# Single-block teams at the start of the second pass, and a written-out order of its last blocks, in a graph-and-experts kernel

**Trace summary.** One profiled execution on the slowest core, in us unless ns is written; L12 is line 12 of the kernel. 1 busy time (PEld: TensorE's weight loads), 2 busy tenths in 40 slices (PEclk: granted clock), 3 DMA queues, 4 the chain that ended last, 5 costly groups with the idle time before them and its releaser, 6 DMA issues.

```text
span 428.7 us, 6817 instructions
## 1 busy us (share of the span) xinstructions
PE 368.3 (86%) x2350; PEld 233.7 (55%) x2350; DVE 308.5 (72%) x768; ACT 253.8 (59%) x564; POOL 269.0 (63%) x311
## 2 busy tenths in 40 slices
PE   5879988999999999986754936999999999898764
PEld 4545544555565666644322614767675757564541
DVE  5787837857686997937648774989897888864621
ACT  5868644331115757894957467877868686662210
POOL 5843557777777887777778877787777777200000
PEclk9999989899999999999695996999999999998986
DMA  7801138777777656698665567777677777300100
GB/s 237 297 2 50 69 110 249 223 239 246 230 233 238 185 162 196 198 276 314 193 185 162 165 180 199 220 214 208 215 210 213 214 214 223 110 24 26 50 26 24
DMA packets 32450, 75.37 MB, mean 176 GB/s; under 512 B 10888, under 2 KB 10888, under 8 KB 32416
## 3 DMA queue, kind: packets, MB, share of 16 engines
q0 software_dynamic: 17920, 58.73, 47.0%
q1 hardware_dynamic: 14496, 16.20, 10.9%
HBM read 66.53 MB, written 8.39 MB: 175 GB/s over the span
## 4 chain that ended last, share of the span: by engine, by line
POOL 36%; PE 35%; issue 12%; DVE 6%; ACT 6%; DMA 3%; SPq 1%; POOLq 0%; ACTq 0%; DVEq 0%
POOL rows L480 36%; PE bank L1074 18%; PE bank L1188 8%; PE bank L1145 5%; DMA acc<-in_x_dram 2%; PE bank L1108 1%; DMA rows<-h_dram,at_i 1%; ACT wg_in L680 1%; ACT xn L525 1%; ACT junk L515 1%; DVE sharedT L1006 1%; ACT junk L517 1%; PE bank L1276 1%; ACT ratio_rows L570 1%; DVE wgT L767 1%
## 5 line engine op out<-in xcount | busy, mean ns | idle before, releaser
L480 POOL DMA_INDIRECT rows<-h_dram,at_i x224 | 241.1, 1076 | 74.8 <-issue 67.4
L1188 PE MATMUL bank<-rows,wsel 128*128 128x512 f16 x448 | 122.7, 393 | 11.1 <-DVE rows L875 7.1
L570 ACT ACTIVATE ratio_rows<-rows,ratio 128x512 f16<-128x512 f16 x128 | 81.5, 711 | 28.5 <-DMA rows<-h_dram,at_i 28.4
L1188 PEld LDWEIGHTS bank<-rows,wsel 128*128 128x128 f16 x448 | 60.6, 138 | 51.4 <-issue 14.2
L1074 PE MATMUL bank<-w2s,sharedT 128*128 128x512 f16 x192 | 47.4, 400 | 5.4 <-DVE sharedT L1006 5.4
L1074 PE MATMUL bank<-wgT,xnT 128*128 128x512 f16 x192 | 47.0, 397 | 2.2 <-DVE xnT L780 2.1
L875 DVE TENSOR_TENSOR rows<-rows,ratio_rows 128x2048 f16<-128x2048 f16 x32 | 39.0, 1219 | 10.2 <-ACT ratio_rows L570 10.1
L1145 PE MATMUL bank<-sort_tiles 128*128 128x192 f16 (+1 forms) x256 | 45.1, 341 | 1.1 <-DVE sort_tiles L811 1.1
L1074 PE MATMUL bank<-xnT,w1s 128*128 128x256 f16 (+1 forms) x432 | 45.1, 268 | 0.0
L1074 PEld LDWEIGHTS bank<-xnT,w1s 128*128 128x128 f16 x432 | 40.0, 102 | 5.3
L1145 PEld LDWEIGHTS bank<-sort_tiles 128*128 128x128 f16 x256 | 29.1, 116 | 13.7 <-DVE sort_tiles L811 1.9
(11 more groups left out here) (167 smaller groups left out, 535.6 us busy)
## 6 DMA issues: line engine op xcount, KB each, us to landing
out_dram<-result SPq DMA_DIRECT2D x16, 256.0 KB, 3.6
rows<-h_dram,at_i POOLq DMA_INDIRECT x224, 3.9
acc<-in_x_dram SPq DMA_DIRECT2D x3, 1024.0 KB, 9.2
h_dram<-result SPq DMA_DIRECT2D x8, 256.0 KB, 3.9
h_dram<-sharedT SPq DMA_DIRECT2D x7, 256.0 KB, 3.8
acc<-in_x_dram SPq DMA_DIRECT2D x2, 512.0 KB, 4.1
wg_in<-in_L_gnn_weight_dram SPq DMA_DIRECT2D x1, 1024.0 KB, 7.2
sort_tiles<-in_L_ffn_W_dram SPq DMA_DIRECT2D x4, 256.0 KB, 6.6
```

The source lines that it names most:

```text
L480: g.indirect_dma_start(row_tile(n, t), None, h_dram[0:EARLY * P if c == ONE else N, :], bass.IndirectOffsetOnAxis(ap=at_i[c][:, b, t:t + 1 ...
L570: last = nc.scalar.activation(ratio_rows[:, k % 2, t, :], row_tile(n, sub * TI + t)[:, 0:D], ACT.Copy, scale=ratio[c][:, b, sub * TI + t:s ...
L1188: last = nc.tensor.matmul(out_ap, left, right, start=(first and t == 0 and i == 0), stop=(t == m - 1 and i == len(terms) - 1))
```

**Old kernel.**

- time, median of 3 runs (lowest to highest): 434.56 us (430.64 to 434.98)
- the profiled execution's own time, its span: 430.45 us, 428.7 us
- PE (TensorE matmuls) busy: 368.3 us, 86%
- DVE (VectorE) busy: 308.5 us, 72%
- ACT (ScalarE) busy: 253.8 us, 59%
- POOL (GpSimd) busy: 269.0 us, 63%
- mean granted TensorE clock: 0.947
- the chain that ended last: POOL 36%, PE 35%, issue 12%, DVE 6%, ACT 6%, DMA 3%

**Computes.**

```python
N, D, E = 2048, 512, 32768         # nodes, features, edges; dst is sorted
x = x + gnn(layernorm(x), W, src, dst, edge_weight)
x = x + ffn(layernorm(x))

def gnn(x, weight, row, col, vals):
    h = einsum('nf,ef->ne', x, weight)
    return segment_sum(vals[:, None] * h[col], row, num_segments=N)

def ffn(x):                        # 8 experts, hidden size 64, the 2 best per token
    scores = softmax(x @ Wg + bg)
    top, idx = top_k(scores, 2);  top = top / sum(top)
    combine = sum(one_hot(idx, 8) * top[..., None], axis=1)
    h = gelu(einsum('td,edf->etf', x, W1) + b1)
    return einsum('te,etd->td', combine, einsum('etf,efd->etd', h, W2) + b2)
```

**Modification.** The first two blocks of the second pass become teams of one. For the first three periods (`FILL`) TensorE's order is turned round: spread, transposes, gates, up product and down product stand in front of the messages of the period's own team; ScalarE and VectorE get an order to match, with the normalisation of a single block right behind its sum. The rows of the first block are multiplied and folded during the last block of the first pass, in front of its sum's addition. Both halves of the weights W1 and W2 are split before the loop or in its first period. The first three gathers of the second pass wait for each ring slot's own last use. Periods 3 to 8 keep the old order. From the last block's messages on, the order of all three engines is written out, and the up product of the last team goes into the two banks of the messages' sums. The steps of a period are now small functions (`token_hi`, `team_hi`, `gate_tanh`, `normalised`, `copy_shares`, `gelu` on ScalarE; `token_low`, `share_product`, `team_low`, `two_best`, `make_shares`, `scale_and_shift` on VectorE), with the same instructions in them as before.

```diff
@@ -65,8 +65,9 @@
 
-PERIODS = len(TEAMS) + 2
+TEAMS = ((0,), (1,)) + tuple((b, b + 1) for b in range(2, NB - 2, 2)) + ((NB - 2,), (NB - 1,))
+FILL = 3
+TAIL = len(TEAMS) - 1
 TW = 2 * P
 GROUPS = ((0, 2), (2, 4), (4, 8), (8, 12), (12, 16))
...
                 return b - RING[ONE] + 1
-            return (14, 15, 16)[b] if b < RING[TWO] else NB + b - RING[TWO] + 1
+            return NB + b - RING[TWO] + 1
...
+        def up_bank(q, i):
+
+            return bank[(SUM_BANK[TWO] if q == TAIL else UP)[i]]
...
-                wait(g, sums_done, slots_free(n))
+                if c == ONE or b >= RING[c]:
+                    wait(g, sums_done, slots_free(n))
                 for t in range(GT[c]):
+                    if c == TWO and b < RING[c]:
+                        g.wait_ge(sums_done, NB - RING[ONE] + (r * GT[c] + t) // GT[ONE] + 1)
                     g.indirect_dma_start(row_tile(n, t), None, h_dram[0:EARLY * P if c == ONE else N, :],
                                          bass.IndirectOffsetOnAxis(ap=at_i[c][:, b, t:t + 1], axis=0))\
...
+                if u == NB - 1:
+                    split_hi(s_small, 96, gws[:, 0, :, :], gw_in[:, :, :])
+                    split_hi(s_small, 96, b2s[:, :], b2_in[:, :])
+                    a.wait_ge(ratio_made, 1)
+                    a.wait_ge(hot_used, STEPS - 2)
+                    for sub in range(2):
+                        times_ratio(NB, sub)
                 for s in steps_in(u - 1):
                     if s % GT[HOT] == GT[HOT] - 1:
                         hot_high(s // GT[HOT])
-                if u == NB - 1:
-                    split_hi(s_small, 96, gws[:, 0, :, :], gw_in[:, :, :])
-                    split_hi(s_small, 96, b2s[:, :], b2_in[:, :])
...
-            a.wait_ge(ratio_made, 1)
-            for sub in range(2):
-                times_ratio(NB, sub)
             split_hi(s_w1, 16 * KD, w1s[:, 0, :, :], w1_in)
-
-            times_ratio(NB + 1, 0)
-
-            for q in range(PERIODS):
-                now, last, past, then = team(q), team(q - 1), team(q - 2), team(q + 1)
-                for i, b in enumerate(last):
+            split_hi(s_w2, 16, w2s[:, 0, :, :], w2_in)
...
+            for q in range(FILL):
+                now, then = team(q), team(q + 1)
+                token_hi(q - 1)
+                team_hi(q - 2)
+                gate_tanh(q - 1)
+                gelu(q - 1)
+                copy_shares(q - 1)
...
+                centred_squares(now[0])
+                if len(now) == 1:
+                    normalised(q)
+                times_ratio(NB + then[0], 0)
+                times_ratio(NB + then[0], 1)
+                if len(now) == 2:
+                    centred_squares(now[1])
+                    normalised(q)
+                if len(then) == 2:
+                    times_ratio(NB + then[1], 0)
...
+                if u == NB - 1:
+                    for sub in range(2):
+                        fold(NB, sub)
                 add_messages(u)
...
-            for sub in range(2):
-                fold(NB, sub)
+            split_low(3, w1s[:, 1, :, :], w1_in, w1s[:, 0, :, :])
...
+            select(NB + 1)
+            for q in range(FILL):
+                now, past, then = team(q), team(q - 2), team(q + 1)
+                token_low(q - 1)
+                share_product(q - 2)
+                team_low(q - 2)
+                two_best(q - 1)
+                make_shares(q - 1)
+                if past:
+                    finish(past[0])
+                if len(now) == 2:
+                    fold(NB + now[1], 0)
+                add_and_mean(now[0])
+                if len(now) == 2:
+                    fold(NB + now[1], 1)
+                    select_next(now[0])
+                else:
+                    scale_and_shift(q)
+                    select_next(now[0])
+                fold(NB + then[0], 0)
+                if len(now) == 2:
+                    add_and_mean(now[1])
+                    scale_and_shift(q)
+                    select_next(now[1])
+                fold(NB + then[0], 1)
                 if q == 0:
-                    split_low(3, w1s[:, 1, :, :], w1_in, w1s[:, 0, :, :])
                     split_low(4, w2s[:, 1, :, :], w2_in, w2s[:, 0, :, :])
...
+            finish(NB - 5)
+            share_product(TAIL - 2)
+            token_low(TAIL - 1)
+            add_and_mean(NB - 1)
+            team_low(TAIL - 2)
+            two_best(TAIL - 1)
+            scale_and_shift(TAIL)
+            make_shares(TAIL - 1)
+            finish(NB - 4)
+            token_low(TAIL)
+            finish(NB - 3)
+            two_best(TAIL)
+            share_product(TAIL - 1)
+            make_shares(TAIL)
+            team_low(TAIL - 1)
+            share_product(TAIL)
+            finish(NB - 2)
+            team_low(TAIL)
+            finish(NB - 1)
...
+            for q in range(FILL):
                 now, last, past = team(q), team(q - 1), team(q - 2)
-                if now:
-                    messages_of(now[0], 0)
                 if past:
                     spread_shares(q - 2)
-                for i, b in enumerate(last):
-                    transpose_block(i, b)
-                if now:
-                    messages_of(now[0], 1)
+                if last:
+                    transpose_team(q - 1)
+                    gates(q - 1)
+                    up_product(q - 1)
+                if past:
+                    down_product(q - 2, 0, past[0])
+                messages_of(now[0], 0)
+                if last:
+                    transpose_shares(q - 1)
+                messages_of(now[0], 1)
                 if len(now) == 2:
                     messages_of(now[1], 0)
-                if last:
-                    gates(q - 1)
-                if past and now:
-                    down_product(q - 2, 0, past[0])
+                    messages_of(now[1], 1)
...
+            messages_of(NB - 1, 0)
+            spread_shares(TAIL - 2)
+            transpose_team(TAIL - 1)
+            messages_of(NB - 1, 1)
+            gates(TAIL - 1)
+            up_product(TAIL - 1)
+            down_product(TAIL - 2, 0, NB - 4)
+            transpose_team(TAIL)
+            transpose_shares(TAIL - 1)
+            down_product(TAIL - 2, 1, NB - 3)
+            gates(TAIL)
+            spread_shares(TAIL - 1)
+            up_product(TAIL)
+            down_product(TAIL - 1, 0, NB - 2)
+            transpose_shares(TAIL)
+            spread_shares(TAIL)
+            down_product(TAIL, 0, NB - 1)
```

More of the change, by code:

```diff
@@ L631, in centred_squares, with token_hi @@
                                      accum_out=squares[:, b:b + 1]).then_inc(squares2_made, 1)
[L633 to L635 removed]
             split_hi(s_w1, 16 * KD, w1s[:, 0, :, :], w1_in)
[L638 to L642 removed]
+            split_hi(s_w2, 16, w2s[:, 0, :, :], w2_in)
+            def token_hi(q):
+                for i, b in enumerate(team(q)):
                     a.wait_ge(yT_moved, b + 1)
@@ L645, in _, with team_hi, gate_tanh @@
                                          ACT.Copy, scale=SC_X).then_inc(yT_hi, 1)
-                if past:
-                    width = len(past) * P
-                    a.wait_ge(shared_made, q - 1)
+            def team_hi(q):
+                if team(q):
+                    width = len(TEAMS[q]) * P
+                    a.wait_ge(shared_made, q + 1)
                     nc.scalar.activation(teamT[:, 0, :, 0:width], shared[:, :, 0:width], ACT.Copy).then_inc(shared_hi, 1)
+            def gate_tanh(q):
+                if team(q):
+                    a.wait_ge(top_known, q + 1)
+                    nc.scalar.activation(tanh_half[:, 0:len(TEAMS[q]), :], lead[:, 0:len(TEAMS[q]), :], ACT.Tanh, scale=0.5)\
+                      .then_inc(tanh_done, 1)
@@ new lines, in normalised, with copy_shares @@
+            def normalised(q):
+                if team(q):
+                    a.wait_ge(shift_known, q + 1)
+                    for i, b in enumerate(TEAMS[q]):
+                        nc.scalar.activation(xn[:, i, :], acc[:, b, :], ACT.Identity, bias=shift[:, b:b + 1],
+                                             scale=rstd[:, b:b + 1]).then_inc(y_made, 1)
+            def copy_shares(q):
+                if team(q):
+                    width = len(TEAMS[q]) * P
+                    a.wait_ge(shareT_moved, q + 1)
+                    nc.scalar.activation(shareT[:, q % 2, 0:width], share_columns(0, width), ACT.Copy)\
+                      .then_inc(shareT_made, 1)
@@ new lines, in gelu, with centred_squares @@
+            def gelu(q):
+                if team(q):
+                    width = len(TEAMS[q]) * P
+                    a.wait_ge(up_done, q + 1)
+                    for k in range(KF):
+                        final = nc.scalar.activation(hidden[:, k, 0:width], up_part(q, k, width), ACT.Gelu,
+                                                     bias=b1_col[:, k:k + 1], scale=1.0 / (SC_X * SC_M))
```

(130 more changed lines are left out.)

19 lines of the change are left out of this document (6 added, 13 removed).

**Outcome.** New time over old: 1.020, so slower.

| | before | after |
|---|---|---|
| time, median (lowest to highest) of 4 runs each | 432.86 us (430.64 to 434.98) | 441.12 us (440.18 to 443.87) |
| ratio, 95% interval | | 1.020 (1.012 to 1.028) |
| span of the profiled execution | 428.7 us | 442.1 us |
| PE busy | 368.3 us | 372.1 us |
| mean granted TensorE clock | 0.947 | 0.919 |

The change made the kernel 2% slower.

A forecast was written before the change was run, and what follows sets the result against it. TensorE was taken to set the pace in the second half. From 434.6 us, 3.5 us at the start and 7.5 us in the drain came off: 423.6, say 424 us, 8 in 10 between 417 and 430.5.

The forecast's parts named there:

- The drain: Last blocks written out: xn of block 15 about 5 us earlier, last down product some 7.5 us earlier.
- The start: Start of the second pass: early fold and single blocks gain 3.5 us, after TensorE's added idle times.
- The walk: TensorE idles about 7 us each for blocks 0 and 1, about 5 us for 2 and 3; level at 261 us.
- GpSimd's stream as free of waits: Second half: GpSimd issues its 224 gathers without waiting, the last at about 366 us; earlier slot waits are worth nothing.
- the start's difference did reach the end: Between start and drain: the loop keeps its order, so the start's gain of 3.5 us should reach the end.
- two narrow up products: Up products of the single blocks: the extra narrow ones cost under 0.5 us.
- its strongest rival: Start: FFN before messages makes 9 to 10 us holes per single block; 12 us lost, about 439 us; slower 0.05.
- it left the middle full: Within the 439 us rival: the wide middle stays full while single blocks make holes at the start.
- messages 4 us sooner: Start: folding the first rows during the last block of the first pass starts the messages about 4 us sooner.

**Why the prediction was wrong.**

The main cause: at the start of the second pass the FFN of a single block stands in front of the next block's messages in TensorE's order, and TensorE has nothing else to do while that block's chain of small steps runs. With TensorE's messages put first again, and nothing else undone, 9 us (by the medians) to 14 us (by the ratios) of the 16 us lost at the start came back. The change has a part that gains about 7 us and a part that loses about 16 us; the prediction (424 us, from 434.6 us less 3.5 us at the start and 7.5 us at the end) had the end right within 1 us and the start with the wrong sign. Measured were 441.1 us against 432.9 us, a ratio of 1.020.

**The drain: right within 1 us.** The prediction said that with the last blocks written out, the last normalisation would come 5 us earlier and the last down product 7.5 us earlier. In the trace, counted from the addition of block 15's sum, its normalised rows come 6.0 us sooner and the last down product 6.9 us sooner, and the drain takes 30.8 us in place of 37.6 us. With this part of the change alone (and the change to the gathers' waits) the kernel took 425.35 us, a ratio of 0.981 (0.975 to 0.986).

**The start: the step that failed.** The prediction walked through the first periods with a stop of about 7 us for each of blocks 0 and 1 and another of 5 us, and found TensorE level with the old kernel at 261 us, one down product ahead. Measured, TensorE stood 16.4 us (8.5 + 7.9) for block 0, 12.3 us (4.9 + 7.4) for block 1 and 3.0 us for blocks 2 and 3, and the sums of blocks 1 and 2 came 23.6 and 26.6 us behind the block ahead of each (6.9 and 17.7 us in the old kernel). The sum of block 4, at 265.5 us in the old kernel, came 12.5 us later in the new one, once the 3.8 us by which the profiled execution entered the second pass later are taken off. GpSimd gathers a block in about 10.5 us (15 gathers in 20 us between 280 and 300 us), so TensorE took messages at less than half the rate at which the rows could come. Three things were mis-sized or left out:

- The walk had one stop for each single block. The stops that it had priced came to 16.4 us (8.5, 4.9 and 3.0) against its 19 us; a second stop for each, until ScalarE and VectorE had split the transposed rows into halves, it put at nothing, and those were 7.9 and 7.4 us. The two engines' own orders put 5.0 and 7.4 us of ratio work and the folds, for block 0 also the split of W2, in front of the split. This is where the second stop of each block shows in the trace, but it is not the main cause: with the split moved ahead of that work, the stops fell from 7.9 and 7.4 to 1.4 us, others of 2.6 and 5.7 us came up, and the kernel still took 437.5 us (1.011). With the ratio work moved ahead of the normalisation, the time before the first stop grew as the second shrank, and the kernel took 440.2 us (1.020). As long as the messages of the next block wait behind this block's FFN, sum, normalisation, ratio work, split, gates and up product are one ring, and moving a piece within it changes little.
- The walk took GpSimd's stream as free of waits. In the second pass of the old kernel it was; the 7.4 us of its idle time that are no issue time (74.8 - 67.4) lie ahead of it. With the sum of block 2 late, its ring slot was free only at 265 us, and GpSimd stopped 16.0 us. The late rows then held up ScalarE, and TensorE waited 4.4 us for a gelu at 301 us. With the same 3.8 us taken off, the sum of block 5 came 12.2 us behind the old kernel and that of block 6, behind this wait, 16.0 us; until block 15 this stayed so (16.5 us). So the start's difference did reach the end, as the prediction had it, but as a loss.
- The prediction gave two narrow up products in place of a wide one "under 0.5 us" more. At full clock that holds: 2 x 2.84 us against the 5.40 us of the old kernel's wide one, 0.3 us more. But TensorE had stood still before each; the granted clock was 0.50 from 222 to 231 us and 0.54 and 0.52 over the two products, the lower of its two levels, 1.2 GHz, for nearly all of them. They took 5.07 and 5.18 us, 4.85 us more than the wide one, of which 4.6 us are the clock's. By that, one of their 48 matmuls took 5.07 / 48 = 106 ns, and 2.84 / 48 = 59 ns where the granted clock was 1.00. The Trainium skill has the two levels in "TensorE: Matmul & The Clock Gate", under "What's actually happening", and under "Wait — 56ns, not 53.3ns?" about 107 ns from one matmul of 128 columns to the next at 1.2 GHz and about 56 ns at 2.4 GHz. The trace agrees with the first and is 6% above the second.

Of the 16.5 us lost up to the last block's sum, 10.7 us are more idle time of TensorE in the 96 us from the end of the first pass on, and 4.6 us the two up products at the lower clock.

**What shows the cause.** In the changed kernel with one thing turned round, TensorE's messages ahead of the FFN in the first three periods, the median fell from 441.1 to 431.9 us (four runs, 426.7 to 435.0 us) and the ratio from 1.020 to 0.988 (0.980 to 0.996). The same step in the kernel with the next block's ratio work ahead of the normalisation took the median from 440.2 to 427.9 us and the ratio from 1.020 to 0.986. So TensorE's order was worth 9 to 12 us by the medians and about 14 us by the ratios, out of 16 to 17. With teams of one but all engines in the old order, and the new drain, the kernel took 425.1 us (0.982), and with pairs 425.4 us (0.981). So teams of one lose no time in the old order; the new orders do. The prediction named the mechanism as its strongest rival, holes of 9 to 10 us per single block and 439 us, and gave a slower kernel one chance in twenty; the holes were 16 and 12 us. That its 439 us lie near the 441 us measured is in part luck: it left the middle full, where TensorE stopped 4.4 us for late rows.

**The early fold: a gain that got stuck.** The prediction counted on messages 4 us sooner. TensorE did begin the rows' messages 6.3 us behind the start of the first pass's last block in place of 10.1 us. But VectorE took up block 0's sum only 14.2 us behind that point in place of 16.6 us, since the low half of W1 (2.3 us) and a selection matrix (1.4 us) stood before it.

**What stays open.** TensorE's order isn't the whole loss. With its messages first the kernel took 431.9 us, and 427.9 us with the ratio work moved ahead as well; with all three engines in the old order and teams of one it took 425.1 us. What is left between them is the order of ScalarE and VectorE with the early fold and the early splits of W1 and W2, and the place of the FFN's steps in TensorE's order, which the old one has between the messages' halves. In the traces TensorE waited 23.5 us for folded rows between 200 and 300 us with its messages first, 15.3 us with the ratio work moved ahead as well, and 9.2 us in the old order, so that part costs something; how much (3 to 7 us by the medians, 2 us by ratios whose intervals overlap) and which of its pieces isn't shown.

**What to carry to other kernels.**

An engine that takes its work in a fixed order should have, between the step that starts a chain on other engines and the step that needs its end, work that doesn't hang on that chain; where the consumer was moved ahead of independent work here, the gap became as long as the chain. "Never waited before" is a statement on the old pace: before counting on a producer's free run, work out when the consumer's later finish frees its slots. When a change has two parts at two ends of the program, price each end from its own walk and give the one with the longer chain of small steps the wider range.

**What the runs showed of the hardware.**

Every engine runs its own program in order, and this made one ring of TensorE, ScalarE and VectorE. TensorE's long stops for blocks 0 and 1 came to 28.7 us in the changed kernel. With the split of the transposed rows moved ahead on ScalarE and VectorE they came to 24.3 us, now partly before the shares and the second block's up product, and with the next block's ratio work moved ahead to 26.2 us, now mostly before the normalised rows: the stops changed their releaser without getting much shorter. The Trainium skill says in "Trainium Architecture — The Big Picture", under "Inside one NeuronCore", that each engine has its own stream of instructions and that they meet only through semaphores. The traces agree, with GpSimd's 16.0 us stop released by a TensorE row and TensorE's 7.9 us stop by a VectorE row.

A stop cost twice here. Beside 10.7 us of idle time, the lower clock behind the stops (0.54 and 0.52 granted) cost the two up products 4.6 us. With TensorE's messages first again, both took 2.84 us.
